# Real values and the first two pairs' queries and keys moved in the order of a fused recommendation tower

## The chip, the cores and the metric

The kernel runs on 8 cores of one Trainium2 chip. Each core computes 128 of the 1024 rows with all weights; the cores exchange nothing. The metric is the device time in microseconds of the slowest core. Times in the profile count from the start of the span of one core.

## What is computed

`reference()` runs two encoders (a real and an imaginary one) over the same rows, an attention of 8 heads over 4 states of 512 numbers each, a mixing by phases, a measurement and a small dense tower. Cut to what the change touches:

```python
def enc(W1, b1, g, be, W2, b2):
    h = gelu(_ln(x @ W1.T + b1, g, be))
    return (h @ W2.T + b2).reshape(Bsz, N, D)
sr, si = enc(er...), enc(ei...)              # N = 4 states, D = 512
qr, kr, vr = heads(sr @ Wq_r.T + bq_r), heads(sr @ Wk_r.T + bk_r), heads(sr @ Wv_r.T + bv_r)
qi, ki, vi = heads(si @ Wq_i.T + bq_i), heads(si @ Wk_i.T + bk_i), heads(si @ Wv_i.T + bv_i)
ar = qr kr + qi ki;  ai = qi kr - qr ki      # over the 64 numbers of a head
mag = sqrt(ar ** 2 + ai ** 2 + 1e-08) * HD ** (-0.5)
w = softmax(mag);  out_r, out_i = w vr, w vi
```

Real values, queries and keys need the real states alone.

## The kernel before, in words

**Stream of weights.** All weights come as 172 chunks and a few more, each 128 x 1024 numbers of f32 (512 KB), in the order of the table STREAM (L50). SP issues their loads in that order (`load`, L383) into rings of raw slots: 10 slots for the encoders' chunks, 6 behind them (`ring`, L77; the border is ENCODERS, L58). A load waits until the low part of the chunk that had the slot is made. x_again, 1 MB, is loaded by SP ahead of the chunk of QK1_R.

**Splitting.** A product of full precision is made of three matmuls (`mm3`, L121): high part by high part, high by low, low by high. So each chunk is rounded to its high part, by ACT (`highs`, L459; L464) or, for every eighth encoder chunk, by DVE (L778), and DVE makes the low part from raw and high (`lows`, L773; L131). The parts stand in 7 slots for the encoders' chunks (hi_ring, lo_ring and hi_more, lo_more) and in 5 behind them; a slot is free once PE has used its chunk (`wait_split_slot`, L368, counts the chunks used).

**Order.** The order of each engine's work is written out by hand, with `highs(until)` and `lows(until)` in between: each makes all parts up to chunk `until`, and what stands behind it in the engine's queue waits for that. PE runs the first layers (L1_R, L1_I), then the second ones (L2_R, L2_I), 32 chunks each, in 4 blocks of 8 chunks; a block is one state of 512 columns. Of each block ACT copies the bank to rows (`state_rows`, L500), PE transposes these (`turn_state`, L1147; L1138), ACT makes the state's high part with the bias (`state_high`, L507) and DVE its low part (`state_low`, L806). The values (`values`, L1153: 4 groups of rows, 2 chunks, 48 matmuls) need all four real, or imaginary, states. A pair of heads has its queries and keys in one real and one imaginary chunk (`queries_keys`, L1171: 12 matmuls for the queries, 12 for the keys). ACT copies them with their biases (`queries_out`, L522, `keys_out`, L532), and DVE makes a swapped copy of the keys (`keys_swapped`, L817).

**Scores.** `scores` (L1186; L1195) makes four groups of a pair's products into two banks in turn; group g waits until DVE has read group g - 2. DVE masks and reduces each group (`magnitudes`, L833), ACT takes the root (`root`, L542), DVE takes off the maximum (`less_top`), ACT the exponential (`exponential`, L546), each with its table load, DVE divides (`weights`), POOL spreads the weights (`spread`, L438), PE turns them (`turn_weights`, L1199), ACT copies them (`weights_out`, L550) and PE multiplies with the values (`attend`, L1206; `attended_high`, `attended_low`).

**PE's order before** around the change: the four blocks of L2_I; real values; the last imaginary state is turned; pair 0's real queries and keys; imaginary values; pair 0's imaginary queries and keys; then for each pair j from 1: its real queries and keys, the scores of pair j - 1 (for j from 2 in two halves, with the weights of pair j - 2 turned between them), its imaginary queries, attention of pair j - 2, its imaginary keys.

Results of matmuls go to three banks in turn in the order of OUTPUTS (L291); `bank_free` (L1079) waits for whoever reads the output three before.

Of the kernel before, what the change touches and what calls it, by code (L numbers as in the profile page):

```python
# [33 lines left out]
N = 4  # L34
# [15 lines left out]
STREAM = [("L1_R", 32), ("L1_I", 32), ("L2_R", 32), ("L2_I", 32),  # L50
          ("V_R", 2), ("QK0_R", 1), ("V_I", 2), ("QK0_I", 1), ("QK1_R", 1), ("QK1_I", 1),
# [6 lines left out]
ENCODERS = FIRST["V_R"]  # L58
# [15 lines left out]
EARLY_SPLIT = range(FIRST["INT"], FIRST["INT"] + 4)  # L74

# [58 lines left out]
def tower(nc, xT, w_all, ident_d, mask_d, vec_d, b1_d, att_b_d, rows_d, ids, tbl_0, tbl_1, tbl_2, tbl_3, y_d):  # L134
    tables = [tbl_0, tbl_1, tbl_2, tbl_3]

    with ExitStack() as ctx:
# [154 lines left out]
        for layer in ("L1_R", "L1_I", "L2_R", "L2_I"):  # L292
            OUTPUTS += [((layer, cb), FIRST[layer] + (cb + 1) * CB) for cb in range(4)]
        for j in range(PAIRS):
            for part in "RI":
                if j == 0:
                    OUTPUTS += [((f"V_{part}", g), FIRST[f"V_{part}"] + 2 if g == G - 1 else None) for g in range(G)]
                c = FIRST[f"QK{j}_{part}"]
                OUTPUTS += [((f"Q_{part}", j), None), ((f"K_{part}", j), c + 1)]
# [6 lines left out]
        OUTPUTS += [(("MEAS_R", 0), None), (("MEAS_I", 0), FIRST["MEAS"] + 4)]  # L306
        NTH = {name: i for i, (name, _) in enumerate(OUTPUTS)}
# [148 lines left out]
        def _(act):  # L456
# [222 lines left out]
            for j in range(1, PAIRS):  # L679
# [3 lines left out]
                if j >= 2:  # L683
                    weights_out(j - 2)
# [5 lines left out]
                if j >= 2:  # L690
                    attended_high(j - 2)
# [77 lines left out]
        def _(dve):  # L769
# [47 lines left out]
            def keys_swapped(j, ri):  # L817

                dve.wait_ge(k_made, 2 * j + ri + 1)
# [171 lines left out]
            keys_swapped(0, 1)  # L991
            for j in range(1, PAIRS):
                lows(FIRST[f"QK{j}_R"] + 1 + AHEAD_LATER)
                magnitudes(j - 1)
                keys_swapped(j, 0)
                less_top(j - 1)
                lows(FIRST[f"QK{j}_I"] + 1 + AHEAD_LATER)
                weights(j - 1)
                if j >= 2:
                    attended_low(j - 2)  # L1000
                keys_swapped(j, 1)
# [71 lines left out]
        def _(pe):  # L1073
# [5 lines left out]
            def bank_free(*name):  # L1079
# [8 lines left out]
                if what[0] == "L":  # L1088
                    pe.wait_ge(enc_out, NTH[what, i] + 1)
                elif what[0] == "V":  # L1090
                    pe.wait_ge(v_made, ri * G + i + 1)
                elif what[0] == "Q":
                    pe.wait_ge(q_made, 2 * i + ri + 1)
                elif what[0] == "K":
                    pe.wait_ge(k_swapped, 2 * i + ri + 1)
# [27 lines left out]
            def layer2_block(e, n):  # L1123
                name = ("L2_R", "L2_I")[e]
                bank_free(name, n)
                for q in range(CB):
                    c = FIRST[name] + n * CB + q
# [58 lines left out]
            def scores(j, groups):  # L1186
                pe.wait_ge(q_made, 2 * j + 2)
                pe.wait_ge(k_made, 2 * j + 2)
                pe.wait_ge(k_swapped, 2 * j + 2)
# [374 lines left out]
```

## Time and profile before

| | us |
|---|---|
| median of 3 runs | 456.88 |
| the 3 runs | 456.88, 455.91, 471.11 |
| the profiled execution | 454.86 |
| its span, slowest core (6) | 453.0 |
| spans of all cores | 447.4 to 453.0 |
| PE busy | 425.3 (94%) |
| DVE, ACT busy | 320.3 (71%), 286.0 (63%) |
| DMA queue q1: packets moved | 95.69 MB |

The time of an execution is that of its slowest core and what lies around its span, 1.9 us in the profiled one. PE's busy time is modelled from starts, and matmuls overlap: two starts 0.23 us apart are each shown as some 0.4 us long. In a timeline row stand the start, the time of the row, engine, line, operation, what is written and read, and in brackets how long the engine stood idle before it and what ended that. DMA work is limited in the first half of the span and light in the second.

### The profile page before, as it was taken

The numbers are of one execution on the slowest core, as the hardware profiler recorded it, in microseconds if no ns is written. First come the engines' busy times: TensorE is split into PE (matmuls) and PEld (weight loads), VectorE is DVE, ScalarE is ACT, GpSimd is POOL, SyncE is SP. The second block draws the span as 40 slices with busy tenths as digits, with TensorE's granted clock in tenths as the row PEclk, the third lists the DMA queues.
The fourth block names the chain that finished last, engine by engine and source line by source line (L and its number), as shares of the span: only waits on it lengthen the run. The fifth ranks groups of instructions, "written<-read, shape, count | busy, mean of one in ns | idle before, by whom it ended". The sixth has DMA issues, their size and how long they took to land.

```text
span 453.0 us, 5255 instructions; the slowest of 8 cores (447.4 to 453.0 us)
## 1 busy us (share of the span) xinstructions
PE 425.3 (94%) x1940; PEld 333.3 (74%) x1940; DVE 320.3 (71%) x381; ACT 286.0 (63%) x410; POOL 28.3 (6%) x24
## 2 busy tenths in 40 slices
PE   0899999699999999999999999998999999999997
PEld 0566776477777888887688878886788887978846
DVE  2578886888959999988832476778775389995121
ACT  2556657988689986756844747767888574240134
POOL 2200000000000000000000001101280000003000
PEclk9999999899999999999999999999999999999999
DMA  7999999999999999999972321002535344137010
GB/s 153 328 331 340 329 328 331 337 331 319 335 344 306 328 334 342 332 325 310 285 285 94 108 77 48 0 2 93 181 145 185 103 152 146 65 118 265 14 46 0
DMA packets 27228, 96.20 MB, mean 212 GB/s; under 512 B 3650, under 2 KB 3779, under 8 KB 27075
## 3 DMA queue, kind: packets, MB, share of 16 engines
q1 hardware_dynamic: 26354, 95.69, 63.8%
q10 hardware_dynamic: 722, 0.17, 0.3%
q8 instruction: 15, 0.25, 0.2%
q14 instruction: 9, 0.07, 0.1%
q0 software_dynamic: 128, 0.01, 0.1%
HBM read 95.86 MB, written 0.00 MB: 212 GB/s over the span
## 4 chain that ended last, share of the span: by engine, by line
PE 53%; DMA 18%; DVE 13%; ACT 8%; issue 5%; SPq 2%; POOL 0%; ACTq 0%
PE bank L124 13%; PE bank L126 12%; PE bank L125 12%; DMA raw_more<-w_all 12%; DVE lo_ring L131 6%; DMA raw_ring<-w_all 6%; ACT hi_ring L464 3%; PE bank L1326 2%; PE bank L1195 2%; DVE lo_more L131 2%; PE bank L1337 2%; PE bank L1228 2%; PE bank L1138 1%; SPq L389 1%; PE bank L1214 1%
## 5 line engine op out<-in xcount | busy, mean ns | idle before, releaser
L131 DVE TENSOR_TENSOR lo_ring<-raw_ring,hi_ring 128x1024 fp32r<-128x1024 f32 x86 | 104.7, 1238 | 30.8 <-ACT hi_ring L464 30.0
L464 ACT CAST hi_ring<-raw_ring 128x1024 fp32r<-128x1024 f32 x80 | 82.6, 1052 | 34.7 <-DMA raw_ring<-w_all 25.0
L131 DVE TENSOR_TENSOR lo_ring<-raw_more,hi_ring 128x1024 fp32r<-128x1024 f32 x36 | 43.1, 1221 | 3.9 <-ACT hi_ring L464 3.4
L124 PE MATMUL bank<-hi_ring,x_hi 128*128 128x512 f32 x92 | 38.9, 422 | 6.9 <-DVE lo_ring L131 6.7
L464 ACT CAST hi_ring<-raw_more 128x1024 fp32r<-128x1024 f32 x32 | 33.2, 1050 | 13.2 <-DMA raw_more<-w_all 12.5
L124 PE MATMUL bank<-hi_ring,h_hi 128*128 128x512 f32 x92 | 36.9, 401 | 0.3 <-DVE lo_ring L131 0.3
L125 PE MATMUL bank<-lo_ring,x_hi 128*128 128x512 f32 x92 | 37.0, 403 | 0.0
L126 PE MATMUL bank<-hi_ring,x_lo 128*128 128x512 f32 x92 | 37.0, 402 | 0.0
L126 PE MATMUL bank<-hi_ring,h_lo 128*128 128x512 f32 x92 | 36.4, 395 | 0.0
L125 PE MATMUL bank<-lo_ring,h_hi 128*128 128x512 f32 x92 | 36.3, 394 | 0.0
L124 PEld LDWEIGHTS bank<-hi_ring,x_hi 128*128 128x128 f32 x92 | 17.6, 192 | 20.1 <-DVE lo_ring L131 11.3
L131 DVE TENSOR_TENSOR lo_more<-raw_ring,hi_more 128x1024 fp32r<-128x1024 f32 x22 | 26.5, 1221 | 2.2 <-ACT hi_more L464 1.9
L443 POOL TENSOR_TENSOR wbd<-mask,wts 128x1024 f32<-128x1024 f32 x4 | 7.7, 1914 | 305.4 <-DVE wts L864 305.4
L124 PE MATMUL bank<-s_hi,hi_ring 128*128 128x512 f32 x64 | 26.1, 407 | 0.0
L126 PE MATMUL bank<-s_hi,lo_ring 128*128 128x512 f32 x64 | 25.3, 395 | 0.0
L125 PE MATMUL bank<-s_lo,hi_ring 128*128 128x512 f32 x64 | 25.2, 394 | 0.0
L464 ACT CAST hi_more<-raw_ring 128x1024 fp32r<-128x1024 f32 x20 | 20.6, 1052 | 4.8 <-DMA raw_ring<-w_all 4.6
L124 PE MATMUL bank<-hi_ring,a_hi 128*128 128x512 f32 (+1 forms) x64 | 21.8, 341 | 0.9 <-DVE lo_ring L131 0.8
L126 PE MATMUL bank<-hi_ring,a_lo 128*128 128x512 f32 (+1 forms) x64 | 21.6, 338 | 0.0
L125 PE MATMUL bank<-lo_ring,a_hi 128*128 128x512 f32 (+1 forms) x64 | 21.6, 338 | 0.0
L126 PEld LDWEIGHTS bank<-hi_ring,x_lo 128*128 128x128 f32 x92 | 17.8, 194 | 4.3
L124 PEld LDWEIGHTS bank<-hi_ring,h_hi 128*128 128x128 f32 x92 | 17.3, 188 | 4.9 <-DVE lo_ring L131 1.2
(193 smaller groups left out, 928.7 us busy)
## 6 DMA issues: line engine op xcount, KB each, us to landing
raw_ring<-w_all SPq DMA_DIRECT2D x127, 512.0 KB, 8.8
raw_more<-w_all SPq DMA_DIRECT2D x50, 512.0 KB, 11.6
pre<-xT SPq DMA_DIRECT2D x4, 256.0 KB, 9.7
x_again<-xT SPq DMA_DIRECT2D x1, 1024.0 KB, 11.2
rows<-rows_given SPq DMA_DIRECT2D x1, 768.0 KB, 4.9
ident<-ident_given ACTq DMA_DIRECT2D x1, 64.0 KB, 9.5
strength<-tbl,idx POOLq DMA_INDIRECT x4, 6.4
vec<-vec_given ACTq DMA_DIRECT2D x1, 48.0 KB, 10.6
```

What stands on the lines that cost most here:

```text
L124: nc.tensor.matmul(out, s_hi, m_hi, start=start, stop=False, skip_group_check=shared_bank)
L125: nc.tensor.matmul(out, s_hi, m_lo, start=False, stop=False, skip_group_check=shared_bank)
L126: return nc.tensor.matmul(out, s_lo, m_hi, start=False, stop=stop, skip_group_check=shared_bank)
L131: return engine.tensor_tensor(lo, full, hi.bitcast(F32), ALU.subtract)
L389: sp.dma_start(w_raw(c), w_all[c]).then_inc(w_in[RAW_SLOT[c]], 16)
L443: nc.gpsimd.tensor_tensor(wbd[:].rearrange("p q (m b) -> p (q m) b", m=N), mask[:].unsqueeze(1).broadcast_to([P, QG * N, GB]), wts[:].rear ...
L464: nc.scalar.copy(w_hi(c), w_raw(c)).then_inc(w_hi_act, 1)
L1138: tr = nc.tensor.transpose(turn_bank(i)[:, t * P:(t + 1) * P], of[:, t * P:(t + 1) * P], ident[:])
L1195: mm = nc.tensor.matmul(bank[6 + g % 2][:, h * 2 * P:(h + 1) * 2 * P], qs[:, j % 2, h, g * P:(g + 1) * P], ks[:, j % 2, h, :, g], start=Tr ...
L1228: mm = nc.tensor.matmul(mm_bank("TOP", half)[:], x_again[:, k], w_raw(TOPX[q])[:, kc * D:(kc + 1) * D], start=k == parts[0] * KC, stop=k = ...
L1326: mm = nc.tensor.matmul(weight_bank(j, side), diag[:, d], factor[:, p, SIDES[side]], start=False, stop=p == in_bank[-1], skip_group_check= ...
L1337: mm = nc.tensor.matmul(sup_bank[side][:, t * P:(t + 1) * P], mixed[:, j, part, at_column:at_column + P], ident[:], start=j == 0 and t == ...
```

## The change

The three chunks V_R (2) and QK0_R (1) are put into the stream behind the first 8 chunks of L2_I, whose other 24 are now called L2_I_REST, and QK1_R is put ahead of V_I. PE runs real values and pair 0's real queries and keys behind the first block of L2_I, pair 1's real ones behind the last block, then the imaginary values, pair 0's imaginary queries and keys, pair 1's imaginary queries, half of pair 0's scores, pair 1's imaginary keys, the other half, pair 2's real queries and keys, all scores of pair 1, and so on. ACT and DVE follow in their hand-written orders. The turning of the last real state is put after 4 chunks of L2_I instead of 8. The border of the rings moves from chunk 128 to chunk 131. Counts on semaphores follow the new order.

```diff
-STREAM = [("L1_R", 32), ("L1_I", 32), ("L2_R", 32), ("L2_I", 32),
-          ("V_R", 2), ("QK0_R", 1), ("V_I", 2), ("QK0_I", 1), ("QK1_R", 1), ("QK1_I", 1),
+STREAM = [("L1_R", 32), ("L1_I", 32), ("L2_R", 32), ("L2_I", 8), ("V_R", 2), ("QK0_R", 1), ("L2_I_REST", 24),
+          ("QK1_R", 1), ("V_I", 2), ("QK0_I", 1), ("QK1_I", 1),
...
-ENCODERS = FIRST["V_R"]
+ENCODERS = FIRST["QK1_R"]
...
+def layer_chunk(name, block):
+
+    if name == "L2_I" and block:
+        return FIRST["L2_I_REST"] + CB * (block - 1)
+    return FIRST[name] + CB * block
...
+        PAIR_ORDER = [(0, 0), (1, 0), (0, 1), (1, 1), *((j, ri) for j in (2, 3) for ri in range(2))]
...
@@ ACT @@
-            for n in range(4):
-                highs(FIRST["L2_I"] + CB * (n + 1) + AHEAD)
-                state_rows(1, n)
-                if n == 0:
-                    state_high(0, 3)
-                else:
-                    state_high(1, n - 1)
+            highs(FIRST["L2_I"] + 4 + AHEAD)
+            state_high(0, 3)
+            highs(FIRST["L2_I"] + CB + AHEAD)
+            state_rows(1, 0)
+            highs(FIRST["L2_I"] + CB + SPLIT + SPLIT_MORE)
             act.wait_ge(att_b_in, 16)
             for g in range(G):
                 values_out(0, g)
-            state_high(1, 3)
-            highs(FIRST["QK0_R"] + AHEAD_LATER)
+            highs(FIRST["V_R"] + 2 + SPLIT + SPLIT_MORE)
             queries_out(0, 0)
             keys_out(0, 0)
+            for n in range(1, 4):
+                highs(layer_chunk("L2_I", n) + CB + AHEAD)
+                state_rows(1, n)
+                state_high(1, n - 1)
+            queries_out(1, 0)
+            state_high(1, 3)
+            keys_out(1, 0)
             highs(FIRST["V_I"] + AHEAD_LATER)
             for g in range(G):
                 values_out(1, g)
             highs(FIRST["QK0_I"] + 1 + AHEAD_LATER)
             queries_out(0, 1)
             keys_out(0, 1)
-            for j in range(1, PAIRS):
+            queries_out(1, 1)
+            highs(FIRST["QK1_I"] + 1 + AHEAD_LATER)
+            keys_out(1, 1)
+            root(0)
+            exponential(0)
+            queries_out(2, 0)
+            keys_out(2, 0)
+            highs(FIRST["QK2_R"] + 1 + AHEAD_LATER)
+            root(1)
+            exponential(1)
+            weights_out(0)
...
@@ DVE @@
-            for n in range(4):
-                lows(FIRST["L2_I"] + CB * (n + 1) + AHEAD)
-                if n == 0:
-                    state_low(0, 3)
-                else:
-                    state_low(1, n - 1)
+            lows(FIRST["L2_I"] + 4 + AHEAD)
+            state_low(0, 3)
+            lows(FIRST["L2_I"] + CB + SPLIT + SPLIT_MORE)
             dve.wait_ge(att_b_in, 16)
+            lows(FIRST["V_R"] + 2 + SPLIT + SPLIT_MORE)
+            keys_swapped(0, 0)
+            for n in range(1, 4):
+                lows(layer_chunk("L2_I", n) + CB + AHEAD)
+                state_low(1, n - 1)
             dve.wait_ge(mask_in, 16)
             state_low(1, 3)
-            lows(FIRST["QK0_R"] + AHEAD_LATER)
-            keys_swapped(0, 0)
+            keys_swapped(1, 0)
             lows(FIRST["QK0_I"] + 1 + AHEAD_LATER)
             keys_swapped(0, 1)
-            for j in range(1, PAIRS):
+            magnitudes(0)
+            keys_swapped(1, 1)
+            less_top(0)
+            lows(FIRST["QK1_I"] + 1 + AHEAD_LATER)
+            weights(0)
+            keys_swapped(2, 0)
+            lows(FIRST["QK2_R"] + 1 + AHEAD_LATER)
+            magnitudes(1)
+            less_top(1)
...
@@ PE @@
-            for n in range(N):
+            layer2_block(1, 0, range(4))
+            turn_state(0, 3)
+            layer2_block(1, 0, range(4, CB))
+            values(0)
+            queries_keys(0, 0)
+            for n in range(1, N):
                 layer2_block(1, n)
-                if n == 0:
-                    turn_state(0, 3)
-                else:
-                    turn_state(1, n - 1)
-            values(0)
+                turn_state(1, n - 1)
+            queries_keys(1, 0, [0])
             turn_state(1, 3)
-            queries_keys(0, 0)
+            queries_keys(1, 0, [1])
             values(1)
             queries_keys(0, 1)
-            for j in range(1, PAIRS):
+            queries_keys(1, 1, [0])
+            scores(0, range(2))
+            queries_keys(1, 1, [1])
+            scores(0, range(2, G))
+            queries_keys(2, 0)
+            scores(1, range(G))
+            queries_keys(2, 1, [0])
+            turn_weights(0)
+            queries_keys(2, 1, [1])
+            attend(0)
+            for j in range(3, PAIRS):
                 queries_keys(j, 0)
                 scores(j - 1, range(2))
-                if j >= 2:
-                    turn_weights(j - 2)
+                turn_weights(j - 2)
```

How ACT's rows stand at the end of the last encoder layer, before: the CAST rows are the chunks' high parts, s_rows the copy of the layer's last block, s_hi a state's high part (two states here), v the real values.

```order
L464 CAST hi_ring<-raw_ring 128x1024 x5
L505 COPY s_rows<-bank 128x512
L511 ACTIVATE s_hi<-bank,vec 128x4x32 x4
L519 COPY v<-bank 128x8x64 x4
L511 ACTIVATE s_hi<-bank,vec 128x4x32 x4
L464 CAST hi_ring<-raw_ring 128x1024
L528 ACTIVATE qs<-bank,att_b 64x512 x2
L537 ACTIVATE ks<-bank,att_b 64x512 x2
```

And of the changed kernel, the same place (line numbers are those of the changed file; qs and ks are now pair 1's real queries and keys, v the imaginary values):

```order
L484 CAST hi_ring<-raw_ring 128x1024 x6
L525 COPY s_rows<-bank 128x512
L531 ACTIVATE s_hi<-bank,vec 128x4x32 x4
L548 ACTIVATE qs<-bank,att_b 64x512 x2
L531 ACTIVATE s_hi<-bank,vec 128x4x32 x4
L557 ACTIVATE ks<-bank,att_b 64x512 x2
L539 COPY v<-bank 128x8x64 x4
```

The values have gone from between the two states, and queries have come there.

How DVE's rows stand around the scores of pair 1, before: the first ks is the swap of pair 1's imaginary keys, prod and arai are the four groups of pair 1's scores, the last ks is the swap of pair 2's real keys.

```order
L864 TENSOR_TENSOR wts<-mag,tot 128x32
L828 TENSOR_SCALAR ks<-bank,att_b 64x512 x2
L840 TENSOR_TENSOR prod<-bank,mask 128x512
L845 TENSOR_REDUCE arai<-prod 128x16
...
L848 TENSOR_TENSOR arai<-arai 128x64
L850 TENSOR_TENSOR mag<-arai 128x32
L830 TENSOR_SCALAR ks<-bank,att_b 64x512 x2
```

And of the changed kernel: the first ks is the swap of pair 1's imaginary keys, the second that of pair 2's real keys, and the prod behind it the first group of pair 1's scores.

```order
L888 TENSOR_TENSOR mag<-arai 128x32
L866 TENSOR_SCALAR ks<-bank,att_b 64x512 x2
L892 TENSOR_REDUCE top<-mag 128x8
...
L902 TENSOR_TENSOR wts<-mag,tot 128x32
L868 TENSOR_SCALAR ks<-bank,att_b 64x512 x2
L878 TENSOR_TENSOR prod<-bank,mask 128x512
L883 TENSOR_REDUCE arai<-prod 128x16
```

The swap of pair 2's real keys has gone from behind pair 1's groups to ahead of them.

## Rows read from the trace of the kernel before

**Rows 1.** The cores' spans and mean granted clock

```profile
core 0: 452.2 us, clock 0.985
...
core 6: 453.0 us, clock 0.996
```

**Rows 2.** The page's 40 slices of the span: what DMA moved

```profile
GB/s 153 328 331 340 329 328 331 337 331 319 335 344 306 328 334 342 332 325 310 285 285 94 108 77 48 0 2 93 181 145 185 103 152 146 65 118 265 14 46 0
```

**Rows 3.** Timeline of PE, core 6: start, us, what [idle before, ended by]

```profile
185.49 0.60 PE L1138 MATMUL bank<-ident,s_rows 128*128 128x128 f32 x4
197.03 0.60 PE L1138 MATMUL bank<-ident,s_rows 128*128 128x128 f32 x4
...
218.08 0.50 PE L124 MATMUL bank<-hi_more,h_hi 128*128 128x512 f32 x1 [0.90 <-DVE lo_more L131]
...
222.36 0.60 PE L1138 MATMUL bank<-ident,s_rows 128*128 128x128 f32 x4
222.82 0.47 PE L124 MATMUL bank<-hi_ring,s_hi 128*128 128x512 f32 x1
...
234.45 0.48 PE L124 MATMUL bank<-s_hi,hi_ring 128*128 128x512 f32 x1
```

**Rows 4.** Timeline of PE, core 0: last transposes of the layer, first value matmul

```profile
220.25 0.60 PE L1138 MATMUL bank<-ident,s_rows 128*128 128x128 f32 x4
...
222.00 0.47 PE L124 MATMUL bank<-hi_ring,s_hi 128*128 128x512 f32 x1 [1.15 <-DVE lo_ring L131]
```

**Rows 5.** Timeline of DVE, core 6: a low part, a state's low part

```profile
183.84 1.22 DVE L131 TENSOR_TENSOR lo_ring<-raw_ring,hi_ring 128x1024 fp32r<-128x1024 f32 x1
...
189.48 1.12 DVE L810 SCALAR_TENSOR_TENSOR s_lo<-bank,vec,s_hi 128x128 fp32r<-128x128 f32 x4 [0.31 <-ACT s_hi L511]
```

**Rows 6.** Timeline of ACT, core 6: end of the last layer, pair 0's queries

```profile
224.77 1.05 ACT L464 CAST hi_ring<-raw_ring 128x1024 fp32r<-128x1024 f32 x1 [0.55 <-DMA raw_ring<-w_all]
225.72 0.58 ACT L505 COPY s_rows<-bank 128x512 f32<-128x512 f32 x1
226.20 1.15 ACT L511 ACTIVATE s_hi<-bank,vec 128x128 fp32r<-128x128 f32 x4
...
237.51 1.39 ACT L528 ACTIVATE qs<-bank,att_b 64x512 f32<-64x512 f32 x2 [0.65 <-PE bank L126]
```

**Rows 7.** DMA issues from 238 to 247 us, core 6: count, KB each, median us to landing

```profile
raw_ring<-w_all SPq DMA_DIRECT2D x2, 512.0 KB, 3.3
```

**Rows 8.** Timeline of ACT and DVE, core 6: pair 0's imaginary keys, copied and swapped

```profile
257.05 1.38 ACT L537 ACTIVATE ks<-bank,att_b 64x512 f32<-64x512 f32 x2 [0.76 <-PE bank L126]
...
258.46 1.51 DVE L828 TENSOR_SCALAR ks<-bank,att_b 64x512 f32<-64x512 f32 x2 [1.94 <-ACT ks L537]
```

**Rows 9.** Timeline of PE, core 6: scores of pair 0; first half of pair 1's

```profile
262.44 4.26 PE L1195 MATMUL bank<-ks,qs 128*128 128x256 f32 x16
266.35 0.58 PE L124 MATMUL bank<-s_hi,hi_ring 128*128 128x512 f32 x1
...
277.73 1.89 PE L1195 MATMUL bank<-ks,qs 128*128 128x256 f32 x8
279.46 1.04 PE L1138 MATMUL bank<-ident,wbd 128*128 128x128 f32 x8
```

**Rows 10.** Timeline of DVE, core 6: masking the first group of pair 0's scores

```profile
263.51 0.69 DVE L840 TENSOR_TENSOR prod<-bank,mask 128x512 f32<-128x512 f32 x1 [2.41 <-PE bank L1195]
```

**Rows 11.** Timeline of ACT, core 6: table load and exponential of pair 3

```profile
323.10 1.28 ACT L548 ACT_TABLE_LOAD   x1
324.39 0.23 ACT L548 ACTIVATE mag<-mag 128x32 f32<-128x32 f32 x1
```

**Rows 12.** PE's wait at 84 us; busy time, granted clock, DMA of its window

```profile
83.95 0.51 PE L124 MATMUL bank<-hi_ring,x_hi 128*128 128x512 f32 x1 [3.62 <-DVE lo_ring L131]
...
80.00:90.00 10.00, 6.38 (x22) 4.26 (x21) 8.71 (x9) 8.93 (x14) 0.00 (x0) 0.83 0.98 337
```

**Rows 13.** The page's DMA issues: count, KB each, median us to landing

```profile
raw_ring<-w_all SPq DMA_DIRECT2D x127, 512.0 KB, 8.8
```

More of the change, by code:

```diff
@@ L291, in tower, with layer_outputs, value_outputs, pair_outputs @@
         OUTPUTS = []
[L292 to L299, printed above, removed]
+        def layer_outputs(layer, blocks=range(4)):
+            return [((layer, cb), layer_chunk(layer, cb) + CB) for cb in blocks]
+        def value_outputs(part):
+            return [((f"V_{part}", g), FIRST[f"V_{part}"] + 2 if g == G - 1 else None) for g in range(G)]
+        def pair_outputs(part, j):
+            return [((f"Q_{part}", j), None), ((f"K_{part}", j), FIRST[f"QK{j}_{part}"] + 1)]
+        for layer in ("L1_R", "L1_I", "L2_R"):
+            OUTPUTS += layer_outputs(layer)
+        OUTPUTS += layer_outputs("L2_I", range(1)) + value_outputs("R") + pair_outputs("R", 0)
+        OUTPUTS += layer_outputs("L2_I", range(1, 4)) + pair_outputs("R", 1)
+        OUTPUTS += value_outputs("I") + pair_outputs("I", 0) + pair_outputs("I", 1)
+        for j in (2, 3):
+            OUTPUTS += pair_outputs("R", j) + pair_outputs("I", j)
         OUTPUTS.append((("TOP", 0), TOPX[2] + 1))
@@ L978, in _ @@
                     state_low(0, n - 1)
-            for n in range(4):
-                lows(FIRST["L2_I"] + CB * (n + 1) + AHEAD)
-                if n == 0:
-                    state_low(0, 3)
-                else:
-                    state_low(1, n - 1)
-            dve.wait_ge(att_b_in, 16)
+            lows(FIRST["L2_I"] + 4 + AHEAD)
+            state_low(0, 3)
+            lows(FIRST["L2_I"] + CB + SPLIT + SPLIT_MORE)
+            dve.wait_ge(att_b_in, 16)
+            lows(FIRST["V_R"] + 2 + SPLIT + SPLIT_MORE)
[3 more added lines that the diff above has]
+                state_low(1, n - 1)
             dve.wait_ge(mask_in, 16)
             state_low(1, 3)
-            lows(FIRST["QK0_R"] + AHEAD_LATER)
-            keys_swapped(0, 0)
+            keys_swapped(1, 0)
             lows(FIRST["QK0_I"] + 1 + AHEAD_LATER)
             keys_swapped(0, 1)
-            for j in range(1, PAIRS):
+            magnitudes(0)
[7 more added lines that the diff above has]
+            less_top(1)
+            lows(FIRST["QK2_I"] + AHEAD_LATER)
+            weights(1)
+            keys_swapped(2, 1)
+            lows(FIRST["QK2_I"] + 1 + AHEAD_LATER)
+            attended_low(0)
+            for j in range(3, PAIRS):
                 lows(FIRST[f"QK{j}_R"] + 1 + AHEAD_LATER)
@@ L1088, in bank_free @@
                 if what[0] == "L":
-                    pe.wait_ge(enc_out, NTH[what, i] + 1)
+                    pe.wait_ge(enc_out, 4 * ("L1_R", "L1_I", "L2_R", "L2_I").index(what) + i + 1)
                 elif what[0] == "V":
@@ L1121, in layer1_block, with layer2_block @@
                     mm.then_inc(w_used, 1)
-            def layer2_block(e, n):
+            def layer2_block(e, n, chunks=range(CB)):
                 name = ("L2_R", "L2_I")[e]
-                bank_free(name, n)
-                for q in range(CB):
-                    c = FIRST[name] + n * CB + q
+                if 0 in chunks:
+                    bank_free(name, n)
+                for q in chunks:
+                    c = layer_chunk(name, n) + q
                     if n == 0 and q % 2 == 0:
@@ L1186, in scores @@
             def scores(j, groups):
-                pe.wait_ge(q_made, 2 * j + 2)
-                pe.wait_ge(k_made, 2 * j + 2)
-                pe.wait_ge(k_swapped, 2 * j + 2)
+                pe.wait_ge(q_made, pair_nth(j, 1))
+                pe.wait_ge(k_made, pair_nth(j, 1))
+                pe.wait_ge(k_swapped, pair_nth(j, 1))
                 for g in groups:
@@ L1512, in _layouts @@
         chunks[f"L2_{part}"] = by_blocks(given[f"{e}_W2"].T)
+    chunks["L2_I"], chunks["L2_I_REST"] = chunks["L2_I"][:CB], chunks["L2_I"][CB:]
     for part in "ri":
```

26 lines of the change are left out of this document (15 added, 11 removed).

## The prediction

> **What bounds the kernel now.** I read the cores' spans first, then the page's slices, then TensorE's timeline around the change, and last the ACT, DVE and DMA rows that feed it. The slowest of the eight cores sets the time: core 6 with 453.0 us, core 0 close behind with 452.2 [rows 1]. The slices show two regimes: up to about half of the span the DMA engines move some 330 GB/s, afterwards far less [rows 2]. It looks as if PE waited for weights all through the first half, and as if matmuls put there were free. Busy time can't decide that, because a matmul lasts longer than the next one's start is away; the reader is to look at start times. One block of the last encoder layer is 8 chunks of 6 matmuls and one group of transposes, and takes 197.03 - 185.49 = 11.54 us from transposes to transposes with no wait marked in it: 0.23 us a matmul, which is also what the values take, with chunks of which each serves 24 matmuls (48 in 234.45 - 222.82 = 11.63 us, less 0.36 for transposes) [rows 3]. So PE is its own bound there. The shortage shows only in the blocks behind: three take 222.36 - 185.49 = 36.87 us against 3 x 11.54 = 34.62, with waits for DVE's low parts marked [rows 3]. That is **2.25 us on core 6**. On core 0 the only wait of this stretch is the one before the first value matmul: 222.00 - 220.25 = 1.75 us where core 6 has 222.82 - 222.36 = 0.46, so **1.3 us** [rows 3, 4].
>
> **What is moved.** The real values and pair 0's real queries and keys, 48 + 24 matmuls at 0.235 us = 16.9 us, go behind the first block of the last layer; their three chunks go ahead of its other 24 in SP's queue. Nothing is added to or taken from PE, ACT, DVE or POOL. PE then works 16.9 us on three chunks, while DMA, at 1.6 us a chunk (0.52 MB at 330 GB/s), brings in ten. Behind them 24 chunks need 34.6 us of PE and, less those ten, 22 us of DMA. So the shortage goes: **-2.25 on core 6, -1.3 on core 0**. No more can be won: the moved work still stands on a PE that has no other gap here. x_again and all later chunks now come behind chunk 130 in SP's queue, where DMA has time.
>
> **What becomes late instead.** Four places.
>
> (a) Start of the real values. DVE now makes the state's low parts, 1.12 us, ahead of the low part of the second value chunk. In the profile that chunk's place is done at 183.84 + 1.22 = 185.06; now at 186.2, and PE comes at 185.9 (the 185.49 of its transposes plus their 0.4) [rows 3, 5]. **+0.3** (0 to 1.1).
>
> (b) Start of the imaginary values. Let E be the end of the last layer's matmuls. ACT must now round chunks up to 135 before it copies the last block to rows, and chunk 134 goes into the ring slot that chunk 130, the layer's last, leaves at E. Two casts at 1.05 therefore come behind E, then the copy (0.5), the state of the block before (1.15), pair 1's real queries (1.4) and only then the last state (1.15), on which DVE works 1.12 more: E + 7.4, with handovers 7.6 [rows 5, 6]. PE wants it at E + 0.4 + 2.8 + 0.4 + 2.8 = E + 6.4, after two groups of transposes and pair 1's real queries and keys. **+1.2** (0 if the slot doesn't hold ACT; 6.4 if the chunks come late, rival 3). In the profile the same state was made under 24 matmuls of queries and keys, 5.6 us,, and PE did not wait for it. The chunks should be there: 132 can be issued when chunk 130's low part is made, some 6.3 us before E; 3.3 us to land in a short queue [rows 7] and 1.3 for each of three more put 135 at E + 0.9, just before its cast.
>
> (c) Scores of pair 0. A pair's swapped keys are ready about 3 us after PE's last key matmul: ACT begins at 257.05, DVE ends at 258.46 + 1.51 = 259.97 [rows 8]. PE now has only the 2.8 us of pair 1's imaginary queries meanwhile: +0.35. But these scores are now cut in halves with matmuls between, and one piece of 266.35 - 262.44 = 3.91 us becomes two of about 1.65 (279.46 - 277.73 = 1.73) [rows 9]: -0.6. **-0.3** (-0.6 to +0.5).
>
> (d) Scores of pair 1, the dearest. They were in halves; now all four groups stand directly behind pair 2's real keys. There are two score banks, so group 2 waits until DVE has read group 0. The DVE excerpts show what is queued ahead of that: the swap of pair 2's real keys, which stood behind it. That swap waits for ACT, and PE ends these keys only at T, the start of the scores, so it can't be done before T + 3.0. Then DVE reads group 0 (0.69), group 2 follows, group 3 one DVE step later (two operations like the one of 0.69, 1.35 [rows 10]) and takes 0.8: T + 5.9 at best, against 3.3 for the two halves. ACT makes it later: there these keys now stand behind pair 0's root and exponential. Pair 0's second scores end 5.6 us before T; DVE needs two steps and 0.5 for the squares (an estimate for two small operations), to T - 2.9, then 1.5 to swap pair 1's keys and 0.4 for the maximum, while ACT does root and table load. The exponential ends at T - 0.7, pair 2's queries and keys (1.4 each) at T + 2.1, the swap at T + 3.6 [rows 8]. The scores end at T + 6.5. **+3.3** (2.6 by the keys alone; 4.6 with one table load of 1.28 more on ACT's chain).
>
> That load is where a rule speaks against the change. In the profile it starts at 323.10 and takes 1.28 us, and the exponential starts at 324.39, 0.01 us behind it [rows 11]. The Trainium skill (ScalarE: Activation LUTs, What ACT_TABLE_LOAD costs) says that each switch also costs a drain of about 1.38 us; by that, an estimate from the page, (d) would be 4.7 and the whole 1.4 dearer. The row shows no drain, so the sum goes by the row.
>
> From pair 3 on the order is the old one, the weights of pair 0 are ready before PE turns them, and I find no wait there that a shift of the whole would change.
>
> **Sum.** 0.3 + 1.2 - 0.3 + 3.3 = 4.5 us on every core. Core 6: 453.0 - 2.25 + 4.5 = 455.25; core 0: 452.2 - 1.3 + 4.5 = 455.4, now the slowest: +2.4. The profiled execution took 454.86, so 457.3; the median shown, 456.88, lies 2.0 above the profiled one. I take the middle of the two scales, 457.3 + 1.0 = **458.3 us**: some 0.4% slower, far below the 2% that a measurement of this kernel can tell from no change.
>
> **Rivals.**
> 1. Slower: the clock falls in (d), where PE stands for 2.6 us between groups 1 and 2. The rows bracket it: behind a wait of 3.62 us the granted clock is 0.83 on average over 80 to 90 us, that is 3.4 us at half rate (1.2 instead of 2.4 GHz) [rows 12]; behind one of 0.90 nothing falls [rows 3]. It decides from the length of wait at which the clock goes, which no row here gives. The Trainium skill (TensorE: Matmul & The Clock Gate, HAM oscillation) says that gaps between bursts send the clock back to half; the longer wait agrees. Dense matmuls lose half of 3.4 us: +1.7, 460.0.
> 2. Not slower: the shortage that goes is larger than the profiled execution shows. What differs between executions and cores is when chunks land (2.25 and 1.3 us here). If the 2.0 us between profiled execution and median are all such waits, the change takes them too, and nothing is added to 457.3; with (b) at zero, as ACT might not be held, it is 456.1, under the median. It decides when the slowest core's shortage passes 4.5 us. Against it: core 0 has only 1.3, and early waits differ too.
> 3. Slower: the loads at the change of rings come late. With the page's median of 8.8 us from issue to landing [rows 13] instead of 3.3, chunk 135 lands at E + 6.4, its cast ends at E + 7.4 instead of E + 2.1, and (b) grows by 5.3: 463.6. Against it: that median is mostly of the full queue of the first half.
> 4. It doesn't do what it seems to: were PE short of weights throughout the first half, 16.9 us would vanish, 441. The starts in [rows 3] speak against that.
>
> **Numbers.** Forecast 0.52, rival 1 0.18, rival 2 0.20, rival 3 0.06, rival 4 0.01, anything else 0.03. The forecast's own ends are -1.5 and +2. The range takes in rivals 1 and 2: 455.3 to 462.5. Faster by over 2% only rival 4 gives: 0.01. Slower by over 2% takes 466, rival 3 with rival 1 and more: 0.03. Within 2%: 0.96.
>
> **What would show it.** Right: behind the moved work three blocks of the last layer take 34.6 us without a wait for DVE; PE waits about 1 us for s_lo before the imaginary values; the scores of pair 1 last 6 to 7 us with a gap of 2 to 3 us that DVE's product ends. Wrong: those scores at 3 to 4 us, a granted clock of 0.5 behind them (rival 1), ACT waiting for raw_ring at the end of the layer (rival 3), or a before whose waits in the last layer exceed 4 us when both are timed again (rival 2).

## The result and the profile after

The changed kernel takes 466.58 us in the median where the kernel before, on the same chip, takes 456.39; the ratio is 1.0214, 95% interval 1.0179 to 1.025. The forecast was 458.3 us, 1.4 above the median known then (456.88), with a range up to 462.5; the loss is some 10 us. Ratios leave out runs in a slower state, in which cores show a lower granted clock, and on two of the three chips of the later experiments, called the slow chips below, nearly all runs were in it (0.92 to 0.97 on most cores, with the kernel before too), so that only waits are read there.

The profiled execution takes 465.09 us (454.86 before). The spans of its cores, which answer to [rows 1]:

```profile
core 0: 456.0 us, clock 0.993
core 1: 462.9 us, clock 0.981
...
core 4: 455.1 us, clock 0.992
```

There are two groups: cores 1, 2, 5 and 6 with 461 to 463 us, the others with 454 to 457. Before, they lay between 447.4 and 453.0. I read one core of each group, 1 and 4.

First the places where the loss is not. From the first transposes of the first real state to the first matmul on x_again, all eight cores took 153.6 to 155.9 us before and take 160.3 to 164.3 now. What follows takes 146.3 to 146.5 us on every core in both kernels, so the tail is only shifted. The timeline of PE on core 1, from the last layer to the scores of pair 1, with start, us, and the wait ahead of a row in brackets (it answers to [rows 3, 4, 9]):

```profile
152.30 0.60 PE L1191 MATMUL bank<-ident,s_rows 128*128 128x128 f32 x4
...
187.19 0.39 PE L133 MATMUL bank<-hi_more,h_lo 128*128 128x512 f32 x1
187.88 0.47 PE L131 MATMUL bank<-hi_more,s_hi 128*128 128x512 f32 x1 [0.30 <-DVE lo_ring L138]
...
215.75 0.60 PE L1191 MATMUL bank<-ident,s_rows 128*128 128x128 f32 x4
...
227.31 0.60 PE L1191 MATMUL bank<-ident,s_rows 128*128 128x128 f32 x4
...
238.87 0.60 PE L1191 MATMUL bank<-ident,s_rows 128*128 128x128 f32 x4
...
246.28 0.66 PE L1191 MATMUL bank<-ident,s_rows 128*128 128x128 f32 x4 [4.04 <-ACT s_rows L525]
246.69 0.48 PE L131 MATMUL bank<-s_hi,hi_ring 128*128 128x512 f32 x1
...
251.11 0.39 PE L131 MATMUL bank<-hi_ring,s_hi 128*128 128x512 f32 x1
...
270.43 0.39 PE L133 MATMUL bank<-s_hi,lo_ring 128*128 128x512 f32 x1
271.14 1.96 PE L1248 MATMUL bank<-ks,qs 128*128 128x256 f32 x8 [0.31 <-DVE ks L866]
272.75 0.58 PE L131 MATMUL bank<-s_hi,hi_ring 128*128 128x512 f32 x1
...
275.73 1.89 PE L1248 MATMUL bank<-ks,qs 128*128 128x256 f32 x8
277.27 0.58 PE L131 MATMUL bank<-s_hi,hi_ring 128*128 128x512 f32 x1
...
283.04 1.89 PE L1248 MATMUL bank<-ks,qs 128*128 128x256 f32 x8
287.16 1.13 PE L1248 MATMUL bank<-ks,qs 128*128 128x256 f32 x4 [2.24 <-DVE prod L878]
...
289.99 0.99 PE L131 MATMUL bank<-s_hi,hi_ring 128*128 128x512 f32 x1
...
316.56 0.59 PE L1281 MATMUL bank<-raw_ring,x_again 128*128 128x512 f32 x1
```

The blocks of the layer behind the moved work take 227.31 - 215.75 = 11.56 and 238.87 - 227.31 = 11.56 us without a wait: the stalls of [rows 3, 4] are gone. Then come two waits: one of 4.04 us before the last imaginary state is turned, and one of 2.24 us in pair 1's scores. Behind both the clock falls, as the windows of core 1 show (columns: busy us of PE, PEld, DVE, ACT, POOL, then granted clock, DMA share, GB/s):

```profile
225.00:239.00 14.00, 14.00 (x65) 11.33 (x64) 9.99 (x13) 5.37 (x9) 0.00 (x0) 1.00 0.36 131
239.00:247.00 8.00, 3.96 (x22) 3.06 (x21) 4.90 (x4) 5.46 (x9) 0.00 (x0) 1.00 0.99 314
247.00:251.00 4.00, 4.00 (x12) 3.02 (x11) 2.25 (x8) 2.65 (x8) 0.00 (x0) 0.57 0.97 383
...
288.00:292.00 4.00, 3.81 (x11) 2.84 (x10) 3.77 (x6) 0.00 (x0) 0.00 (x0) 0.57 0.01 4
```

A mean of 0.57 over 4 us is 3.44 us at half rate (1.2 GHz instead of 2.4). The last column tells where to look next: DMA moves 131 GB/s in the 14 us before the first wait and 314 GB/s during it. On a core that is short of weights this is the wrong way round. DMA's slices from 225 to 248 us on core 1, 0.575 us each:

```profile
GB/s 413 378 143 114 185 392 292 43 14 0 0 0 0 0 0 0 0 0 0 0 28 313 378 385 392 299 242 335 271 214 335 271 221 342 349 321 406 406 349 313
```

It stands still for eleven slices, 6.3 us, from 230.2 to 236.5. The rows that say why are a low part on DVE, SP's next group of loads and ACT's queue behind them, all on core 1:

```profile
233.21 1.22 DVE L138 TENSOR_TENSOR lo_ring<-raw_ring,hi_ring 128x1024 fp32r<-128x1024 f32 x1
```

```profile
234.45 12.90 SPq L409 DMA_DIRECT2D raw_ring<-w_all  x10
```

```profile
239.69 1.05 ACT L484 CAST hi_ring<-raw_ring 128x1024 fp32r<-128x1024 f32 x1 [3.72 <-DMA raw_ring<-w_all]
241.09 1.05 ACT L484 CAST hi_ring<-raw_ring 128x1024 fp32r<-128x1024 f32 x1 [0.35 <-DMA raw_ring<-w_all]
243.27 1.05 ACT L484 CAST hi_ring<-raw_ring 128x1024 fp32r<-128x1024 f32 x1 [1.13 <-DMA raw_ring<-w_all]
244.69 1.05 ACT L484 CAST hi_ring<-raw_ring 128x1024 fp32r<-128x1024 f32 x1 [0.38 <-DMA raw_ring<-w_all]
245.65 0.58 ACT L525 COPY s_rows<-bank 128x512 f32<-128x512 f32 x1
```

The four casts are chunks 132 to 135. The border of the rings now lies at 131, and behind it chunk c goes to raw slot c modulo 6. Chunk 132, the first of the imaginary values, so gets slot 0, and slot 0 was last held by chunk 130, the very last of the layer, whose low part is the row on DVE and ends at 234.43. SP issues in order, so 133 to 136 stand behind that one load although their slots (of 121 to 124) have long been free. Before, with the border at 128, chunk 132 followed chunk 120. The load goes out at 234.45, lands at 239.69, and ACT, which must cast up to 135 before it copies the layer's last block to rows, reaches that copy at 245.65. On core 4, the other group, the same rows read:

```profile
230.47 3.12 SPq L409 DMA_DIRECT2D raw_ring<-w_all  x6
```

```profile
233.82 1.05 ACT L484 CAST hi_ring<-raw_ring 128x1024 fp32r<-128x1024 f32 x1 [1.83 <-DMA raw_ring<-w_all]
...
238.43 1.04 ACT L484 CAST hi_ring<-raw_ring 128x1024 fp32r<-128x1024 f32 x1 [0.20 <-DMA raw_ring<-w_all]
```

```profile
234.89 0.60 PE L1191 MATMUL bank<-ident,s_rows 128*128 128x128 f32 x4
240.02 0.66 PE L1191 MATMUL bank<-ident,s_rows 128*128 128x128 f32 x4 [1.76 <-ACT s_rows L525]
244.71 0.50 PE L131 MATMUL bank<-hi_ring,s_hi 128*128 128x512 f32 x1 [1.26 <-DVE s_lo L848]
...
276.75 1.89 PE L1248 MATMUL bank<-ks,qs 128*128 128x256 f32 x8
280.87 1.13 PE L1248 MATMUL bank<-ks,qs 128*128 128x256 f32 x4 [2.23 <-DVE prod L878]
...
282.97 0.58 PE L131 MATMUL bank<-s_hi,hi_ring 128*128 128x512 f32 x1
```

There the load is just as late against the layer (issue 4.4 us before its last transposes on both cores), but lands 3.35 us after its issue instead of 5.24. PE waits twice, 1.76 and 1.26 us, and the clock does not fall.

The fall on core 1 costs next to nothing at this place, although the real keys of pair 1 take 251.11 - 246.69 = 4.42 us there, where the run with all three edits below takes 244.49 - 241.61 = 2.88 at full clock. The imaginary values also need the low part of the last state, and DVE has it on core 1 at 249.79 + 1.13 = 250.92 only:

```profile
249.79 1.13 DVE L848 SCALAR_TENSOR_TENSOR s_lo<-bank,vec,s_hi 128x128 fp32r<-128x128 f32 x4 [1.36 <-ACT s_hi L531]
```

At full clock PE would have stood waiting for it, as it does on core 4. From the turn of the last state to the values core 1 takes 251.11 - 246.28 = 4.83 us and core 4 244.71 - 240.02 = 4.69.

The wait in pair 1's scores is the same on both cores, since it comes from DVE's own order: the swap waits for ACT's copy of the keys, and the product of the first group stands behind the swap (core 1, ACT and then DVE):

```profile
283.45 1.38 ACT L557 ACTIVATE ks<-bank,att_b 64x512 f32<-64x512 f32 x2
...
284.87 1.52 DVE L868 TENSOR_SCALAR ks<-bank,att_b 64x512 f32<-64x512 f32 x2 [1.42 <-ACT ks L557]
286.42 0.69 DVE L878 TENSOR_TENSOR prod<-bank,mask 128x512 f32<-128x512 f32 x1
```

### The profile page after: what moved, and what is told of

Its sections match the earlier page's. It is cut to its first block, busy times and chain, and to the rows that moved or that the text cites. A ratio compares the mean times of both kernels' runs of the same rounds, so it can differ in the third digit from the quotient of the medians.

```text
span 462.9 us, 5255 instructions; the slowest of 8 cores (454.1 to 462.9 us)
## 1 busy us (share of the span) xinstructions
PE 432.2 (93%) x1940; PEld 338.3 (73%) x1940; DVE 320.4 (69%) x382; ACT 286.4 (62%) x409; POOL 28.7 (6%) x24
## 4 chain that ended last, share of the span: by engine, by line
PE 54%; DVE 15%; DMA 14%; ACT 9%; issue 6%; SPq 2%; POOL 0%; ACTq 0%
PE bank L131 13%; PE bank L133 13%; PE bank L132 13%; DMA raw_more<-w_all 12%; DVE lo_ring L138 6%; ACT hi_ring L484 2%; PE bank L1379 2%; PE bank L1248 2%; DMA raw_ring<-w_all 2%; SPq L409 2%; PE bank L1390 2%; DVE lo_more L138 2%; PE bank L1191 2%; PE bank L1281 1%; DVE prod L878 1%
## 5 line engine op out<-in xcount | busy, mean ns | idle before, releaser
L138 DVE TENSOR_TENSOR lo_ring<-raw_ring,hi_ring 128x1024 fp32r<-128x1024 f32 x84 | 102.3, 1239 | 31.3 <-ACT hi_ring L484 30.8
L484 ACT CAST hi_ring<-raw_ring 128x1024 fp32r<-128x1024 f32 x78 | 80.5, 1055 | 31.0 <-DMA raw_ring<-w_all 17.3
L138 DVE TENSOR_TENSOR lo_ring<-raw_more,hi_ring 128x1024 fp32r<-128x1024 f32 x38 | 45.4, 1221 | 3.2 <-ACT hi_ring L484 2.7
L484 ACT CAST hi_ring<-raw_more 128x1024 fp32r<-128x1024 f32 x33 | 34.4, 1051 | 12.5 <-DMA raw_more<-w_all 8.9
L131 PE MATMUL bank<-s_hi,hi_ring 128*128 128x512 f32 x64 | 27.6, 431 | 0.0
L132 PE MATMUL bank<-s_lo,hi_ring 128*128 128x512 f32 x64 | 26.2, 409 | 0.0
```

Of the source, the lines that this page charges most:

```text
L131: nc.tensor.matmul(out, s_hi, m_hi, start=start, stop=False, skip_group_check=shared_bank)
L132: nc.tensor.matmul(out, s_hi, m_lo, start=False, stop=False, skip_group_check=shared_bank)
L138: return engine.tensor_tensor(lo, full, hi.bitcast(F32), ALU.subtract)
L484: nc.scalar.copy(w_hi(c), w_raw(c)).then_inc(w_hi_act, 1)
```

## The experiments

The theory, "two late queues": the loss is (1) the late loads behind the ring's border, which reach PE only because ACT's copy of the last block stands behind their casts, (2) the swapped keys of pair 2 ahead of pair 1's products on DVE, and (3) the half clock behind either wait; by the rows just shown only the one behind pair 1's scores can cost much. The rival, "the moved work": real values inside the layer cost time by themselves, through contention or through ACT and DVE.

All kernels compute the whole reference. Each edit was run first in a group on a slow chip, then again; both expectations are quoted, the first run's first (a chunk's "cut" is its splitting into high and low part). In that first group the medians were 473.42 (slots), 472.61 (queues), 474.50 (sums of squares) and 468.19 us (all three) beside 470.87 for the kernel before. These times decide nothing; PE's waits, which show which queue is late, are read.

What an edit gains is given below as the difference between the changed kernel's 1.0214 and the edit's own ratio. The changed kernel was not timed in the same group as those ratios, and by the two intervals such a difference is uncertain by some 2 us.

**The raw slots shifted, nothing else** (run twice).

```diff
-        return (c - sum(a < c for a in (*aside, *unsplit))) % slots
+        return (c + (2 if slots == RAW else 0) - sum(a < c for a in (*aside, *unsplit))) % slots
```

> The changed kernel with the six raw slots behind the border handed out two places further on, so that chunk 132 takes the slot of chunk 122 instead of that of chunk 130. Theory ring (the loads of chunks 132 to 135 are issued only 4.4 us before the layer's end, since 132 waits for the low part of the layer's last chunk): the four chunks land before the end of the layer, TensorE's wait before it turns the last imaginary state falls from 4.2 us to under 1.2, the half clock behind it is gone (1.55 us), the time falls by 4 to 5 us against the changed kernel's 466, to about 461.5. Theory order (ACT's queue alone, with the split slot of chunk 134, holds the copy): the chunks land early too, but the wait stays at 3 us or more and the time within 2 us of 466.

> The changed kernel with the raw ring's slots shifted by two behind the layers, nothing else. Theory 'late loads': the wait before the turn of the last imaginary state falls from 4.2 to under 1 us and the half clock behind it goes, together 4 to 5.5 us, so 0.988 to 0.992 of the changed kernel, 1.010 to 1.013 of the kernel before. Theory 'order of ACT's work' (copies and cuts of the state are late by themselves, whatever the loads do): the wait stays over 3 us and the time at 1.02 of the kernel before.

PE's wait at the layer's end fell to between 0.73 and 0.89 us in the first run and to 0.46 to 0.88 in the second, on every core, and no half clock follows it. Waits of PE on core 0 in the second run, from the state's first transposes to x_again (what waited, for whom, us in total, times, longest):

```profile
PE bank L1248 <- DVE prod L878: 2.4, 2, 2.2
PE bank L131 <- DVE s_lo L848: 0.9, 1, 0.9
PE bank L1248 <- DVE ks L866: 0.3, 1, 0.3
PE bank L131 <- DVE lo_ring L138: 0.3, 1, 0.3
```

The wait for the copy to rows is gone, and what is left, 0.9 us for s_lo, is the wait that the prediction had put there with 1.2. ACT's last two casts start at 240.61 on this core, 0.3 us behind the layer's last transposes (240.35), and the wait ahead of them is ended by PE, which leaves a slot for a split chunk, and no longer by DMA. The imaginary values start 247.84 - 240.35 = 7.49 us behind the layer, where the changed kernel's eight cores took 9.8 to 12.6: 2.3 to 5.1 us less.

Both runs were on slow chips, so no ratio is given; the only pair of executions that counts gave 462.38 beside 458.55, 1.008. Of the second chip's cores whose mean clock was 0.975 or more, the mean span was 451.5 us before (24 cores, standard error 0.7), 459.7 changed (11, 1.5) and 456.5 with this edit (20, 0.7). That is a gain of 3.2 us where 4 to 5.5 was expected, a difference within this uncertainty.

**The queues of ACT and DVE reordered, loads as late as ever** (run twice): the cuts of chunks 132 and 133 go behind the copy of the last block, those of 134 and 135 behind the imaginary state, pair 1's queries behind that state.

```diff
-                highs(layer_chunk("L2_I", n) + CB + AHEAD)
+                highs(min(layer_chunk("L2_I", n) + CB + AHEAD, FIRST["V_I"]))
                 state_rows(1, n)
                 state_high(1, n - 1)
-            queries_out(1, 0)
+            highs(FIRST["V_I"] + 2)
             state_high(1, 3)
+            queries_out(1, 0)
             keys_out(1, 0)
...
-                lows(layer_chunk("L2_I", n) + CB + AHEAD)
+                lows(min(layer_chunk("L2_I", n) + CB + AHEAD, FIRST["V_I"]))
                 state_low(1, n - 1)
+            lows(FIRST["V_I"] + 2)
```

> The changed kernel with only the order on ACT and DVE altered at the end of the last encoder layer: the copy of the last block stands behind the rounding of chunk 131 instead of 135, and the last state's high part ahead of pair 1's queries; the loads are as late as before. Theory of a queue (late chunks hurt only because ACT's copy stands behind them): the wait of 4.2 us falls below 1, no half clock there, about 460.5 us. Theory of late weights (the imaginary values themselves lack their chunks): chunk 133 still lands some 2 us after the layer's end, but the wait only moves to the first imaginary value matmul and stays over 2 us; about 464.

> The changed kernel with the cuts of the imaginary values behind the last state's copies on ACT and DVE, the loads as late as in the changed kernel. If a late load hurts only the copies that stand behind its cut: the same gain as the shifted slots, 4 to 5.5 us under the changed kernel, 1.009 to 1.013 of the kernel before. If PE needs the late chunks at once in any order, the wait moves to the first imaginary value matmul and the gain is under 2 us.

1.0064 of the kernel before, 1.0038 to 1.009: 1.5% of 456 us, 6.8 us, under the changed kernel; the 4 to 5.5 expected lie within the uncertainty. The load is as late as ever (on core 1 of the second run issued at 231.71, 4.4 us before the layer's last transposes at 236.12), but in both runs PE has no wait left at the layer's end on any core. The 2.2 us of pair 1's scores stay on all; on core 7, the slowest, these are all of PE's waits in the stretch, the 0.6 us standing before the real values:

```profile
PE bank L1250 <- DVE prod L879: 2.4, 2, 2.2
PE bank L131 <- DVE lo_ring L138: 0.6, 1, 0.6
PE bank L1250 <- DVE ks L867: 0.3, 1, 0.3
```

PE doesn't need the late chunks at once. So either edit cures the place: here a late load costs only where something needed sooner stands behind its cast. This order also takes away the wait for s_lo that the shifted slots leave, since the last state now stands ahead of pair 1's queries: the imaginary values start 6.45 us behind the layer instead of 7.49.

**Pair 1's sums of squares ahead of pair 2's swapped keys on DVE, nothing else** (run twice).

```diff
             lows(FIRST["QK1_I"] + 1 + AHEAD_LATER)
             weights(0)
-            keys_swapped(2, 0)
             lows(FIRST["QK2_R"] + 1 + AHEAD_LATER)
             magnitudes(1)
+            keys_swapped(2, 0)
             less_top(1)
```

> The changed kernel with one move on DVE: the masking of pair 1's scores stands ahead of the swap of pair 2's real keys, as in the kernel before. Theory swap: the scores of pair 1 fall from 6.96 us to about 3.9, the half clock behind them is gone on the cores that had it, the time falls by 3 to 4.5 us, to about 462. Rival (ACT's root and exponential hold the chain, not DVE's order): the wait stays or comes back at pair 2's imaginary queries, under 1.5 us won.

> The changed kernel with pair 1's sums of squares ahead of pair 2's swapped keys, nothing else. The wait of 2.2 us in pair 1's scores goes, and the half clock behind it; the waits at the layer's end stay: 3 to 4 us under the changed kernel, 1.011 to 1.015 of the kernel before. If the swapped keys then come late for pair 2's imaginary keys or scores, a wait of 1 us or more appears there and the gain halves.

1.0134 of the kernel before, 1.0101 to 1.0167: 0.8%, 3.65 us, under the changed kernel, within the 3 to 4 expected, though uncertain by some 2. The wait of 2.2 us is gone on all cores in both runs and none appears behind it. At the layer's end the waits stay, on core 0 of the second run longer than any in the changed kernel, and the clock falls behind it:

```profile
PE bank L1191 <- ACT s_rows L525: 6.3, 1, 6.3
...
PE bank L1248 <- DVE prod L878: 0.2, 1, 0.2
```

**All three edits** (run three times).

> The three edits together: ring, order at the layer's end, and DVE's swap. If the two waits and the half clocks behind them are all that the change costs, the time comes to that of the kernel before or just under it: 454 to 457 us, with what is left (0.5 us before the real values, 0.5 us before pair 0's scores) against the waits for weights that it saves. If something else costs as well, 459 or more.

> The changed kernel with all three edits: the shifted slots, the cuts behind the layer put behind the last state on ACT and DVE, and pair 1's sums of squares ahead of pair 2's swapped keys. If the two waits and the half clock behind them are the whole of the loss, it stands within 0.5% of the kernel before (454 to 458 us beside 456), 8 to 10 us under the changed kernel. If something else in the moved work costs time (the values inside the layer, contention of the DMA engines), it stays 1% or more over the kernel before.

> The changed kernel with all three edits, for a verdict beside the kernel before. If the two waits and the half clock behind them are the whole loss: 0.995 to 1.005 of the kernel before, and no wait of PE over 0.6 us at the layer's end or in pair 1's scores. If the moved work itself costs: 1.007 or more.

In the first two runs, on the slow chips, no wait of PE over 0.6 us is left in either place on any core; the second one's median was 472.70 beside 471.76. The third was on the other chip: 0.999 of the kernel before, 0.9964 to 1.0016. In the profile all eight cores take 154.5 to 154.7 us from the first state's transposes to x_again, where the changed kernel takes 160.3 to 164.3. PE's timeline on core 1, the same places as above:

```profile
238.04 0.60 PE L1193 MATMUL bank<-ident,s_rows 128*128 128x128 f32 x4
...
244.49 0.39 PE L131 MATMUL bank<-hi_ring,s_hi 128*128 128x512 f32 x1
...
276.42 2.94 PE L1250 MATMUL bank<-ks,qs 128*128 128x256 f32 x12
279.55 1.13 PE L1250 MATMUL bank<-ks,qs 128*128 128x256 f32 x4 [0.19 <-DVE prod L879]
280.33 0.58 PE L131 MATMUL bank<-s_hi,hi_ring 128*128 128x512 f32 x1
```

Set beside the rows of the changed kernel, this gives the account of the loss. By the last column, the differences leave out next to nothing:

| us longer than with all edits | last transposes of the layer to imaginary values | pair 1's scores | behind them, at half clock | sum | whole stretch |
|---|---|---|---|---|---|
| core 1 | 12.24 - 6.45 = 5.8 | 6.95 - 3.91 = 3.0 | 0.9 | 9.7 | 164.3 - 154.5 = 9.8 |
| core 4 | 9.82 - 6.45 = 3.4 | 6.22 - 3.91 = 2.3 | 0 | 5.7 | 160.3 - 154.6 = 5.7 |

The clock's own part on core 1 is 0.7 + 0.9 = 1.6 us in the second place and, by the rows of the last state above, 4.83 - 4.69 = 0.14 in the first. The two single prices, 6.8 and 3.65 us, add up to 10.4, the whole loss being 10.2 (1.0214 - 0.999); within their uncertainty the two places are independent.

**The real values alone inside the layer** (run twice), pair 0 and pair 1 in the old order, except that pair 0's real queries stand ahead of the turn of the last state. The border lies at chunk 130, where the first loads behind it get the slots of chunks 120 to 125, and ACT's and DVE's queues are as in the second experiment.

```diff
-STREAM = [("L1_R", 32), ("L1_I", 32), ("L2_R", 32), ("L2_I", 8), ("V_R", 2), ("QK0_R", 1), ("L2_I_REST", 24),
-          ("QK1_R", 1), ("V_I", 2), ("QK0_I", 1), ("QK1_I", 1),
+STREAM = [("L1_R", 32), ("L1_I", 32), ("L2_R", 32), ("L2_I", 8), ("V_R", 2), ("L2_I_REST", 24),
+          ("QK0_R", 1), ("V_I", 2), ("QK0_I", 1), ("QK1_R", 1), ("QK1_I", 1),
...
-ENCODERS = FIRST["QK1_R"]
+ENCODERS = FIRST["QK0_R"]
```

> The kernel before with one part of the change alone: the real values (48 matmuls, two chunks) behind the layer's first block, everything else in the old order, the slots of the raw ring counted through and the state's copies ahead of the cuts of the imaginary values. If the saved stalls of 1.3 to 2.25 us are real and what was lost came from pair 0's and pair 1's reordering, it is 0.995 to 1.000 of the kernel before. If values inside the layer are themselves a loss, 1.005 or more.

> The kernel before with the real values alone inside the layer. If the stalls saved behind the layer's first block count on the slowest core: 0.995 to 0.999 of the kernel before. If the slowest core's time is set elsewhere, as its cores of 447 to 457 us on another chip say: 0.999 to 1.003.

The first run, 472.42 beside 471.76 on a slow chip, decides nothing. The second: 0.9987 of the kernel before, 0.9962 to 1.0013. The stretch takes 153.9 to 154.0 us on all eight cores, each with a single wait of PE, 0.3 us before the real values.

The moved values are no loss. Together with the run of all three edits, in which all of the moved work stays moved, this ends the rival. The saved stalls are real, too: cores 0 and 6 of before took 154.9 and 155.9 us for the stretch, less their 1.3 and 2.25 that is 153.6 for both. But the six other cores took 153.6 to 154.6 us, with at most 0.5 us of marked waits, and the eight cores begin the stretch between 147.3 and 151.0 us: whether the slowest core gains depends on which core has the stall, and no gain is told from none here.

**The changed kernel once more**, as anchor of the group on the second slow chip: 481.35 beside 471.76 us. The waits are those described, with a wider spread at the layer's end than expected: 0.3 to 5.3 us for the copy to rows, and 2.2 in pair 1's scores on all eight cores.

> The changed kernel once more, as the anchor of this group. Both theories: 1.015 to 1.025 of the kernel before, with PE's wait of 1.7 to 4.4 us before the turn of the last imaginary state and one of 2.2 us in pair 1's scores.

Neither the run with all three edits nor the one with the values alone is told from the kernel before, as both intervals contain 1; both stand 2.2% under the changed kernel.

## Why the prediction was wrong

- **Bound and saved stalls: right.** PE was its own bound, the stalls went, nothing more came. Their size was right for cores 0 and 6.
- **(a) +0.3: about right.** The real values start 187.88 - 187.19 = 0.69 us behind the last matmul's start instead of 0.23: 0.46.
- **(b) +1.2: the step that failed.** It measured 3.4 to 6.1 us on the eight cores. The way to PE was the one described: without any wait PE reaches the imaginary values 6.45 us behind the layer (worked out: 6.4), and with the slots shifted, so that the chunks are there, 7.49 us behind it (worked out: 7.6). Wrong was "the chunks should be there": on core 1 chunk 135 landed 5.8 us behind the layer, not 0.9. Three inputs make up these 4.9 us. The low part of chunk 130, for which chunk 132's load waits, was put 6.3 us before the layer's end, and it was 4.4. A landing of 3.3 us was taken from a short queue [rows 7], which core 4 has (3.35) and core 1 has not (5.24). And 1.3 us was taken for each further chunk, for which no row stood and beside which the same text has 1.6; core 1 took 1.7 (from 239.69 to 244.69 for three). So the cast of chunk 135 ended 6.9 us behind the layer on core 1 and 4.6 on core 4, not 2.1. The half clock added 0.14 on core 1.
- **(c) -0.3: right.** 1.61 and 1.54 us for the halves, and a start 0.71 - 0.23 = 0.48 late, 3.63 against 3.91 [rows 9]: -0.28.
- **(d) +3.3: right in its way, 0.3 too dear.** Predicted was an end at T + 6.5 with the gap ended by DVE's product; core 4 shows T + 6.2, and ACT's keys end at T + 1.8 and the swap at T + 3.35 on core 1, where T + 2.1 and T + 3.6 stood. The Trainium skill (ScalarE: Activation LUTs, What ACT_TABLE_LOAD costs) adds a drain to each switch of tables, which would have made (d) 4.7 by an estimate from its 1.38 us. The trace shows none: on core 1 the load starts 0.02 us behind the end of the root (280.37) and the exponential 0.12 us behind the end of the load (281.67).
- **The sum.** On core 1 the terms come to 0.46 for (a), 5.79 for (b), -0.28 for (c), 6.95 - 3.3 = 3.65 for (d) and 0.9 at half clock behind it, 10.5 us instead of 4.5; its stretch grew by 164.3 - 153.6 = 10.7.
- **Rivals.** Rival 1, the clock, came true on five of eight cores in (d) (0.7 + 0.9 = 1.6 us; 1.7 was named). On four it also fell in (b), where no fall had been thought of, and cost little there. Rival 3, late loads, given 0.06, is what decided: it priced the end of the cast of chunk 135 at E + 7.4, measured 6.9 on core 1. Its reason was another: not the full queue's 8.8 us [rows 13], but a load released later than thought and five loads going out at once. It should have had the larger chance, since (b) had chunk 135 land at E + 0.9 for a cast at E + 1.05, a margin of 0.15 us under three rough inputs. The 0.03 of both together is where the result lies.

Shown by the experiments: that the two waits and the half clock behind the second are the whole loss, that the ring's slot makes the loads late, and that ACT's queue passes this on. Open is why the load lands in 3.2 to 3.4 us on four cores (0, 3, 4, 7) and in 4.7 to 5.2 on the others. The four slower ones are those that reached the end of the layer last, each counted from its own start, which fits cores in each other's way, but no run tells that apart.

## What to carry to other kernels

Work moved ahead of a border between two rings of buffers moves the border: compute anew which chunk owns each slot behind it, above all whether the first load behind it waits for the last chunk ahead of it, as one such load holds all behind it in an in-order queue. Where an engine's queue puts the preparation of later weights ahead of a copy that TensorE needs next, any late load becomes TensorE's wait; put the copy first. And a wait of some 2 us on TensorE is to be priced with the half clock that may follow it, here 1.6 us on five of eight cores. Where TensorE would soon have to wait for something else anyway, the slow matmuls fill that wait, and the half clock cost 0.14 us here.

## What the runs showed of the hardware

The same wait, 2.2 us in pair 1's scores, was followed by half clock (0.5 granted, some 3.4 us) on cores 0, 1, 2, 5 and 6 and not on 3, 4 and 7, and in the run with the reordered queues on four of eight cores. In the first profile of the changed kernel and the second one of the run with the sums of squares ahead, waits of 3.9 to 4.7 us at the layer's end were followed by it on every core that had one. Those of 5.6 and 6.3 us went with twice as long a stretch, some 6.9 us, which began within the wait, and none of the waits of 1.4 to 2.3 us with a second of 1.25 behind them was followed by it. In the second profile of the changed kernel one of 2.2 us was, on core 1. The Trainium skill (TensorE: Matmul & The Clock Gate, HAM oscillation) has gaps between bursts send the clock back: the long waits agree, and the 2.2 us lie where it goes either way.
